# A graph and expert kernel on one core: ACT and VectorE take the first expert step of each slot before the next pack's coefficients, weights and one-hots

## The chip, the cores and the metric

The kernel runs on one core of one Trainium2 chip. The metric is the device time of one execution in microseconds (us), as the median of several runs. Engines are named as the profile names them: PE is TensorE (PEld its weight loads), DVE is VectorE, ACT is ScalarE, POOL is GpSimd and SP is SyncE. A q behind a name (SPq) is that engine's instruction queue.

## The reference

There are two parts. The first is a graph layer over 6250 nodes of 256 features and 106,250 edges sorted by destination. The second is a mixture of 8 experts, of which every node uses its best two.

```python
h = layernorm(x) @ W_eff.T                       # W with small entries pruned
msg = edge_weight[:, None] * h[src]              # one row per edge
msg = where(norm(msg) < 0.1 * mean_norm and not locked[dst] and src != dst, 0, msg)
x = x + segment_sum(msg, dst) + b
xn = layernorm(layernorm(x)) * gamma + beta
logits = xn @ Wr + br                            # best 2 of 8, softmax over the two
x = x + sum over the two e of w_e * (gelu(xn @ W1[e] + b1[e]) @ W2[e] + b2[e])
```

## The kernel before

**Windows and packs.** The nodes are cut into 49 windows of 128. The edges of a window are two packs of 9 columns of 128 edges each, which makes 98 packs. For each column, POOL gathers 128 rows of h with one indirect DMA (`gather_pack`, 9 per pack). DVE works out the pack's coefficients (`coefs`, six small operations). ACT turns them into 9 tiles of weights (`weigh`, L931). DVE makes a 128x128 one-hot matrix per column from them (`one_hot`, L1231). PE multiplies each with its gathered rows and adds them up (`messages`, L779). The gathered packs lie in a ring of 7 places, so POOL can run some packs ahead.

**After a window.** After each odd pack, DVE adds the messages to x (`sum_window`, L1238) and takes mean and variance. ACT takes the root (L975), DVE the scale (`scale_window`, L1249), and ACT normalises (`normalise`, L940). In the next, even slot PE transposes the window (`turn_window`, L787), ACT copies the result out of PSUM (`save_window`, L947), and PE multiplies it by the router's weights (`route_window`, L797), which stands last in PE's slot.

**Groups and experts.** The windows form six groups of 6, 10, 10, 9, 8 and 6. Two slots after a group's last pack DVE sorts its nodes by expert (`route`, with PE's `count_rows` inside). A few slots later POOL scatters the rows into tiles of 128 nodes with one expert each (`scatter`, L465). SP loads the tiles and W1, and the tiles go through the experts in *steps*. In step j, PE transposes tile j (`turn_rows`, L818), multiplies tile j-1 by W1 (`into_hidden`, L828) and tile j-2 by W2 (`out_of_hidden`, L841). DVE copies the transposed tile j (`keep_rows`, L1323) and finishes tile j-2 (`finish`, L1333). ACT takes the gelu of tile j-1 (`gelu`, L956). Later POOL gathers the results (`gather_outputs`, L479) and DVE adds them (`combine`, L1342), one window per slot.

**Slots.** All engines walk the same 121 slots, each in its own written order, and meet through semaphores only. Slot i holds the messages of pack i and the preparation (`coefs`, `weigh`, `one_hot`) of pack i+1, and a table worked out when the kernel is built (`steps`) says which steps fall into it. Steps of group 0 stand in slots 23 to 33, of group 1 in 38 to 52, of group 2 in 58 to 72, of group 3 in 76 to 89, two per slot. Group 4 has two and three in turn from slot 92 on, with none in slots 97 to 99, and group 5 three per slot from 105. One window is combined in each of the slots 36 to 41, 55 to 64, 75 to 84, and from 92 on except for a gap. The scatters of groups 1 to 4 stand in slots 36, 56, 74 and 90, and the routings they need in slots 33, 53, 71 and 87.

Within a slot with two steps a and b, the written orders before are:

- PE: messages(i); in even slots turn_window; step a; step b; in even slots route_window.
- DVE: coefs(i+1); one_hot for 5 of the 9 columns of pack i+1; keep_rows and finish of step a, then of step b; the other 4 one_hots; in odd slots sum_window; combine; in odd slots scale_window.
- ACT: weigh(i+1); in even slots save_window; gelu of step a; gelu of step b; in odd slots the root and normalise.

## Time and profile before

| | us |
|---|---|
| median of 3 runs | 1688.59 (1688.46 to 1691.41) |
| the profiled execution's own time | 1690.58 |
| its span in the trace | 1688.8 |
| busy in the span: PE / PEld | 1267.3 / 1089.2 |
| busy in the span: POOL | 1100.9 |
| busy in the span: DVE | 939.3 |
| busy in the span: ACT | 728.3 |

The profile is one execution, 2 us above the median of the runs. No engine is busy all the time, so the table alone does not say what bounds the kernel: different stretches have different limits. Times inside the trace are counted from the start of the span.

### The profile page before, as it was taken

The numbers are of one execution on the slowest core, as the hardware profiler recorded it, in microseconds if no ns is written. First come the engines' busy times: TensorE is split into PE (matmuls) and PEld (weight loads), VectorE is DVE, ScalarE is ACT, GpSimd is POOL, SyncE is SP. The second block draws the span as 40 slices with busy tenths as digits, with TensorE's granted clock in tenths as the row PEclk, the third lists the DMA queues.
The fourth block names the chain that finished last, engine by engine and source line by source line (L and its number), as shares of the span: only waits on it lengthen the run. The fifth ranks groups of instructions, "written<-read, shape, count | busy, mean of one in ns | idle before, by whom it ended". The sixth has DMA issues, their size and how long they took to land.

```text
span 1688.8 us, 25309 instructions
## 1 busy us (share of the span) xinstructions
PE 1267.3 (75%) x6960; PEld 1089.2 (64%) x6960; DVE 939.3 (56%) x3001; ACT 728.3 (43%) x1924; POOL 1100.9 (65%) x1123
## 2 busy tenths in 40 slices
PE   5797776776669973699983598986588885789892
PEld 2576665665558862588872477875477774678792
DVE  7779997676635562455553455554455554454233
ACT  5640002554546551366552355653355553542230
POOL 5227787776777637777767777776777777733113
PEclk9985556788889976899996599998699988898996
DMA  9355984449478614788753688863688855766574
GB/s 326 132 150 171 362 276 129 128 126 325 125 233 250 205 65 118 231 256 248 241 147 125 180 254 255 242 205 124 179 250 255 249 169 151 238 205 198 183 246 124
DMA packets 213013, 340.86 MB, mean 202 GB/s; under 512 B 37852, under 2 KB 140707, under 8 KB 211467
## 3 DMA queue, kind: packets, MB, share of 16 engines
q1 hardware_dynamic: 152715, 189.64, 33.9%
q0 software_dynamic: 52608, 142.00, 30.0%
q10 hardware_dynamic: 7552, 7.60, 1.5%
q8 instruction: 59, 0.97, 0.2%
q14 instruction: 79, 0.65, 0.1%
HBM read 263.69 MB, written 81.83 MB: 205 GB/s over the span
## 4 chain that ended last, share of the span: by engine, by line
PE 32%; POOL 22%; DVE 18%; issue 12%; ACT 10%; DMA 4%; ACTq 1%; DVEq 0%; SPq 0%; POOLq 0%
POOL ring L431 14%; PE ps L841 9%; PE ps L779 9%; PE ps L828 8%; ACT keep L931 6%; POOL slot_inputs L465 5%; DVE work L1163 4%; DVE work L1159 3%; PE ps L733 3%; DMA ring<-h_rows,recs 2%; POOL work L479 2%; ACT L956 2%; DVE work L1156 1%; POOL keep L421 1%; ACT work L956 1%
## 5 line engine op out<-in xcount | busy, mean ns | idle before, releaser
L431 POOL DMA_INDIRECT ring<-h_rows,recs x801 | 781.8, 976 | 249.3 <-issue 236.4
L931 ACT ACTIVATE keep<-lockb,coef 128x128 f32<-128x128 f32 x882 | 349.9, 480 | 313.0 <-DVE coef L1224 312.9
L779 PE MATMUL ps<-ring,S 128*128 128x256 f32 x1674 | 425.5, 413 | 24.5 <-DVE S L1231 24.5
L779 PEld LDWEIGHTS ps<-ring,S 128*128 128x128 f32 x1674 | 345.1, 209 | 83.0 <-DVE S L1231 28.1
L1231 DVE SCALAR_TENSOR_TENSOR S<-iota_row,coef,keep 128x128 f32<-128x128 f32 x882 | 293.3, 351 | 86.0 <-ACT keep L931 58.5
L828 PE MATMUL ps<-work,big 128*128 128x128 f32 x2240 | 288.4, 285 | 6.7 <-DMA big<-in_L_ffn_W_dram 5.7
L841 PE MATMUL ps<-big,work 128*128 x1120 | 270.9, 385 | 25.0 <-ACT work L956 23.4
L828 PEld LDWEIGHTS ps<-work,big 128*128 128x128 f32 x2240 | 276.5, 201 | 7.9 <-DMA big<-in_L_ffn_W_dram 6.3
L841 PEld LDWEIGHTS ps<-big,work 128*128 128x128 f32 x1120 | 204.6, 193 | 52.9 <-issue 30.4
L956 ACT ACTIVATE work<-ps,param_cols 128x128 f32<-128x128 f32 x560 | 158.0, 370 | 167.4 <-PE ps L828 166.0
L1333 DVE TENSOR_TENSOR work<-ps,b_b 128x256 f32<-128x256 f32 x140 | 59.4, 424 | 304.7 <-PE ps L841 299.2
L479 POOL DMA_INDIRECT work<-slot_outputs,pos_i x98 | 95.0, 970 | 149.9 <-DVE work L1344 85.2
L751 PE MATMUL ps<-work 128*128 128x147 bf16 x832 | 121.3, 315 | 35.7 <-DVE work L1163 35.7
L465 POOL DMA_INDIRECT slot_inputs<-work,pos_i x98 | 97.6, 996 | 77.4 <-DVEq L1301 48.4
L751 PEld LDWEIGHTS ps<-work 128*128 128x128 bf16 x832 | 99.2, 126 | 57.6 <-DVE work L1163 51.5
L797 PE MATMUL ps<-Wr_scaled,xT 128*128 128x8 f32 x196 | 33.5, 280 | 131.2 <-ACT xT L947 131.2
L797 PEld LDWEIGHTS ps<-Wr_scaled,xT 128*128 128x128 f32 x196 | 34.6, 236 | 137.7 <-ACT xT L947 117.7
L1323 DVE TENSOR_SCALAR work<-ps,param_cols 128x128 f32<-128x128 f32 x280 | 101.1, 402 | 29.1 <-PE ps L818 28.6
L1219 DVE TENSOR_SCALAR coef<-recs 128x9 f32<-128x9 f32 x98 | 18.3, 187 | 165.7 <-DMA ring<-h_rows,recs 157.1
L818 PE MATMUL ps<-ident,big 128*128 128x128 f32 x280 | 57.8, 290 | 67.4 <-DMA big<-slot_inputs 34.0
L818 PEld LDWEIGHTS ps<-ident,big 128*128 128x128 f32 x280 | 37.8, 149 | 85.5 <-issue 39.6
L431 POOL DMA_INDIRECT big<-h_rows,recs_spill x36 | 43.9, 1219 | 68.6 <-issue 68.6
(208 smaller groups left out, 1109.4 us busy)
## 6 DMA issues: line engine op xcount, KB each, us to landing
big<-in_L_ffn_W_dram SPq DMA_DIRECT2D x140, 512.0 KB, 4.8
big<-slot_inputs SPq DMA_DIRECT2D x140, 128.0 KB
slot_outputs<-work SPq DMA_DIRECT2D x140, 128.0 KB
ring<-h_rows,recs POOLq DMA_INDIRECT x801
slot_inputs<-zeros SPq DMA_DIRECT2D x2, 3456.0 KB, 29.0
h_rows<-ring SPq DMA_DIRECT2D x7, 899.5 KB, 5.2
xw<-x_rows SPq DMA_DIRECT2D x49, 128.0 KB
x_rows<-xw SPq DMA_DIRECT2D x49, 128.0 KB, 4.2
```

Source lines behind the costliest of these rows:

```text
L431: g.indirect_dma_start(places[q][:, u, :], None, h_dram, bass.IndirectOffsetOnAxis(ap=idx[:, half * UN + u, 0:1], axis=0)).then_inc(gather ...
L465: g.indirect_dma_start(xs_dram[g_], bass.IndirectOffsetOnAxis(ap=pos_i[0:rows, k, w:w + 1], axis=0), xg[0:rows, w % NXG, :], None).then_in ...
L479: g.indirect_dma_start(y_got[0:rows, w % NXO, k, :], None, ys_dram[g_], bass.IndirectOffsetOnAxis(ap=pos_i[0:rows, k, w:w + 1], axis=0)).t ...
L751: last = pe.matmul(ps[:, 7, 0:3 * WINDOWS], oneB[:, n % 2, t // FINE, :, t % FINE], partA[:, n % 2, t // FINE, :, :, t % FINE].rearrange(" ...
L779: pe.matmul(ps[:, w % 2, 0:D], S[:, t % NS, :], places[place_of[i]][:, u, 0:D], start=(c == 0), stop=(c == COLS - 1)).then_inc(messages_up, 1)
L818: last_one = pe.transpose(ps[:, 2, k * P:(k + 1) * P], xrow[:, n % NXR, k * P:(k + 1) * P], ident[:, :])
L828: last_one = pe.matmul(ps[:, 3 + n % 2, h * P:(h + 1) * P], w1_now[:, n % NW1, k, h * P:(h + 1) * P], xTt[:, n % 2, k, :], start=(k == 0), ...
L841: last_one = pe.matmul(ps[:, 5, 0:D], hidT[:, n % 2, k, :], w2_sb[:, bass.ds(expert * (HC * D) + k * D, D)], start=(k == 0), stop=(k == HC ...
L931: act.activation(keep[:, i % 2, u, :], lockb[:, w % NLOCKB, :], ACT.Identity, scale=coef[:, i % 2, 5, u:u + 1], bias=coef[:, i % 2, 4, u:u ...
L956: last = act.activation(hidT[:, n % 2, k, :], ps[:, 3 + n % 2, k * P:(k + 1) * P], ACT.Gelu, bias=b1T[:, bass.ds(expert * HC + k, 1)])
L1231: dve.scalar_tensor_tensor(S[:, t % NS, :], iota_row[:, :], coef[:, i % 2, 3, u:u + 1], keep[:, i % 2, u, :], ALU.is_equal, ALU.mult).then ...
L1323: last = dve.tensor_scalar(xTt[:, n % 2, k, :], ps[:, 2, k * P:(k + 1) * P], gamma_col[:, k:k + 1], beta_col[:, k:k + 1], ALU.mult, ALU.add)
```

## The change

A function `head(i)` says how many steps of slot i go first: one, or none in the five slots in which DVE routes a group (13, 33, 53, 71, 87) and in slot 99. In every other slot ACT does the gelu of the slot's first step ahead of weigh(i+1), and DVE does keep_rows and finish of the first step ahead of coefs(i+1). The other steps stay where they were. `keep_and_finish` only names the two calls that stood in the loop. The programs of PE, POOL and SP are the same as before.

```diff
+        def head(i):
+
+            return 0 if i - 2 in last_pack else 1
+
@@ ACT
                 for i in range(SLOTS):
+                    for g, j in steps.get(i, ())[:head(i)]:
+                        if 1 <= j <= tiles_of[g]:
+                            gelu(g, j - 1)
                     if i + 1 < PACKS:
                         weigh(i + 1)
...
                     if i % 2 == 0 and 1 <= i // 2 <= WINDOWS:
                         save_window(i // 2 - 1)
-                    for g, j in steps.get(i, ()):
+                    for g, j in steps.get(i, ())[head(i):]:
                         if 1 <= j <= tiles_of[g]:
                             gelu(g, j - 1)
@@ DVE
+                def keep_and_finish(g, j):
+                    if j < tiles_of[g]:
+                        keep_rows(first_tile[g] + j)
+                    if j >= 2:
+                        finish(g, j - 2)
+
...
                 for i in range(SLOTS):
                     ahead = i + 1 < PACKS
+                    for g, j in steps.get(i, ())[:head(i)]:
+                        keep_and_finish(g, j)
                     if ahead:
                         coefs(i + 1)
                         for u in range(5):
...
-                    for g, j in steps.get(i, ()):
-                        if j < tiles_of[g]:
-                            keep_rows(first_tile[g] + j)
-                        if j >= 2:
-                            finish(g, j - 2)
+                    for g, j in steps.get(i, ())[head(i):]:
+                        keep_and_finish(g, j)
                     if ahead:
                         for u in range(5, UN):
                             one_hot(i + 1, u)
```

DVE's instructions around the start of slot 46, an even slot of group 1, before the change. `sc` is the scale of the window just summed, `coef` the coefficients of pack 47, `S` its one-hots; L1323 is keep_rows and L1333 finish of the slot's first step.

```order
L1249 RECIPROCAL sc<-sd 128x1
L1250 SCALAR_TENSOR_TENSOR sc<-mv,sc 128x1
L1219 TENSOR_SCALAR coef<-recs 128x9
L1220 TENSOR_TENSOR coef<-ring,recs 128x9
L1221 SCALAR_TENSOR_TENSOR coef<-coef 128x9
L1222 SCALAR_TENSOR_TENSOR coef<-coef,thr,recs 128x9
L1223 TENSOR_TENSOR coef<-coef,recs 128x9
L1224 TENSOR_TENSOR coef<-recs,coef 128x9
L1231 SCALAR_TENSOR_TENSOR S<-iota_row,coef,keep 128x128 x5
L1323 TENSOR_SCALAR work<-ps,param_cols 128x128 x2
L1333 ISA
L1333 TENSOR_TENSOR work<-ps,b_b 128x256
```

The same place on DVE after the change. The lines have moved by 7: L1330 is keep_rows, L1340 finish, L1226 to L1231 are the coefficients and L1238 the one-hots.

```order
L1256 RECIPROCAL sc<-sd 128x1
L1257 SCALAR_TENSOR_TENSOR sc<-mv,sc 128x1
L1330 TENSOR_SCALAR work<-ps,param_cols 128x128 x2
L1340 ISA
L1340 TENSOR_TENSOR work<-ps,b_b 128x256
L1226 TENSOR_SCALAR coef<-recs 128x9
L1227 TENSOR_TENSOR coef<-ring,recs 128x9
L1228 SCALAR_TENSOR_TENSOR coef<-coef 128x9
L1229 SCALAR_TENSOR_TENSOR coef<-coef,thr,recs 128x9
L1230 TENSOR_TENSOR coef<-coef,recs 128x9
L1231 TENSOR_TENSOR coef<-recs,coef 128x9
L1238 SCALAR_TENSOR_TENSOR S<-iota_row,coef,keep 128x128 x5
```

Keep_rows and finish of the first step stood behind the coefficients and five one-hots, and now stand ahead of them.

ACT's instructions at the same place before: normalise (L940) at the end of slot 45, the nine weights of pack 47 (L931), save_window (L947), and the start of the first step's gelu (L956) with the table that it needs.

```order
L940 ACTIVATE work<-xw,sc 128x256
L931 ACTIVATE keep<-lockb,coef 128x128 x9
L947 COPY xT<-ps 128x256
L956 ISA
L956 ACT_TABLE_LOAD
L956 ACTIVATE work<-ps,param_cols 128x128
```

And after the change, where L944 is normalise, L960 gelu, L935 the weights and L951 save_window:

```order
L944 ACTIVATE work<-xw,sc 128x256
L960 ISA
L960 ACT_TABLE_LOAD
L960 ACTIVATE work<-ps,param_cols 128x128
L960 ISA
L960 ACTIVATE work<-ps,param_cols 128x128
L960 ISA
L960 ACTIVATE work<-ps,param_cols 128x128
L960 ISA
L960 ACTIVATE work<-ps,param_cols 128x128
L935 ACTIVATE keep<-lockb,coef 128x128 x9
L951 COPY xT<-ps 128x256
```

The gelu with its table load went ahead of the weights, and save_window is still directly behind the weights.

## Rows read from the trace of the kernel before

**Rows 1.** the page, chain that ended last: shares of the span by engine

```profile
PE 32%; POOL 22%; DVE 18%; issue 12%; ACT 10%; DMA 4%; ACTq 1%; DVEq 0%; SPq 0%; POOLq 0%
```

**Rows 2.** timeline of POOL at scatters and first gather of outputs (start, us, line, idle before)

```profile
615.63 1.08 POOL L465 DMA_INDIRECT slot_inputs<-work,pos_i  x1 [33.00 <-DVEq L1301]
...
876.09 0.94 POOL L479 DMA_INDIRECT work<-slot_outputs,pos_i  x1 [4.70 <-issue]
...
889.99 1.00 POOL L465 DMA_INDIRECT slot_inputs<-work,pos_i  x1 [0.30 <-issue]
...
1146.30 1.06 POOL L465 DMA_INDIRECT slot_inputs<-work,pos_i  x1 [4.32 <-DVEq L1301]
```

**Rows 3.** windows view, slots 43 to 50: us, busy of the engines, PEclk, DMA share

```profile
751.20:854.00 102.80, 95.43 (x586) 85.50 (x586) 54.19 (x193) 61.71 (x156) 77.99 (x82) 1.00 0.79 239
```

**Rows 4.** timeline of PE, slots 45 and 46 and the start of 47

```profile
776.93 4.14 PE L779 MATMUL ps<-ring,S 128*128 128x256 f32 x18
...
788.38 4.06 PE L779 MATMUL ps<-ring,S 128*128 128x256 f32 x18
793.35 0.44 PE L787 MATMUL ps<-ident,work 128*128 128x128 f32 x2 [0.91 <-ACT work L940]
...
797.36 0.38 PE L818 MATMUL ps<-ident,big 128*128 128x128 f32 x2
...
800.45 1.99 PE L841 MATMUL ps<-big,work 128*128 x8 [0.92 <-ACT work L956]
...
802.63 1.11 PE L779 MATMUL ps<-ring,S 128*128 128x256 f32 x4
```

**Rows 5.** timeline of DVE in slot 45

```profile
778.27 0.17 DVE L1219 TENSOR_SCALAR coef<-recs 128x9 f32<-128x9 f32 x1
...
779.96 1.89 DVE L1231 SCALAR_TENSOR_TENSOR S<-iota_row,coef,keep 128x128 f32<-128x128 f32 x5 [0.56 <-ACT keep L931]
781.77 0.72 DVE L1323 TENSOR_SCALAR work<-ps,param_cols 128x128 f32<-128x128 f32 x2
784.95 0.42 DVE L1333 TENSOR_TENSOR work<-ps,b_b 128x256 f32<-128x256 f32 x1 [2.46 <-PE ps L841]
785.29 0.72 DVE L1323 TENSOR_SCALAR work<-ps,param_cols 128x128 f32<-128x128 f32 x2
...
789.03 1.13 DVE L1231 SCALAR_TENSOR_TENSOR S<-iota_row,coef,keep 128x128 f32<-128x128 f32 x4
790.08 0.41 DVE L1238 TENSOR_TENSOR xw<-xw,ps 128x256 f32<-128x256 f32 x1
```

**Rows 6.** timeline of ACT in slot 46

```profile
794.02 3.58 ACT L931 ACTIVATE keep<-lockb,coef 128x128 f32<-128x128 f32 x9 [0.72 <-DVE coef L1224]
797.50 0.35 ACT L947 COPY xT<-ps 128x256 f32<-128x256 f32 x1
797.87 1.28 ACT L956 ACT_TABLE_LOAD   x1
```

**Rows 7.** timeline of PE at the start of group 1, and slot 62 with a combine before

```profile
686.65 0.69 PE L818 MATMUL ps<-ident,big 128*128 128x128 f32 x2 [6.55 <-DMA big<-slot_inputs]
...
695.78 4.52 PE L779 MATMUL ps<-ring,S 128*128 128x256 f32 x17
...
1015.24 0.44 PE L787 MATMUL ps<-ident,work 128*128 128x128 f32 x2 [1.56 <-ACT work L940]
```

**Rows 8.** timelines of PE and DVE in slots 52 and 53

```profile
870.20 0.44 PE L787 MATMUL ps<-ident,work 128*128 128x128 f32 x2 [0.93 <-ACT work L940]
...
874.76 1.02 PE L797 MATMUL ps<-Wr_scaled,xT 128*128 128x8 f32 x4 [2.36 <-ACT xT L947]
875.64 6.94 PE L779 MATMUL ps<-ring,S 128*128 128x256 f32 x18
...
869.68 0.17 DVE L1219 TENSOR_SCALAR coef<-recs 128x9 f32<-128x9 f32 x1 [0.23 <-DVE sc L1250]
...
878.26 0.23 DVE L1259 TENSOR_TENSOR logits<-ps,br_b 128x80 f32<-128x80 f32 x1
```

## The prediction

> **What bounds the kernel now.** I read the chain that ended last first: PE holds 32% of it, POOL 22%, DVE 18% [rows 1], so no engine bounds the whole, and the chain has to be read by stretches. POOL comes next, since its gathers feed everything: where did it wait? It waited 33.00 us until the scatter of group 1 at 615.63, 4.70 us before the first gather of group 1's outputs at 876.09, nothing beyond its issue gap before the scatter of group 2 at 889.99, and 4.32 us before that of group 3 at 1146.30 [rows 2]. The two scatter waits are for DVE's routing, and the routing comes only when PE and DVE have walked through the slots ahead of it. So wherever PE is late at a routing slot, POOL is late, and the rest follows. Group 2 arrives with hardly any slack.
>
> In the slots with two steps and no combining PE sets the pace. Slots 43 to 50 took 102.80 us with PE busy for 95.43 at full clock [rows 3], that is 25.70 us for a pair of slots. One such pair, slots 45 and 46, shows PE's two waits: 0.91 us for normalise ahead of turn_window (793.35) and 0.92 us for the gelu ahead of the second out_of_hidden (800.45); it ends when the next messages start at 802.63 [rows 4]. In slots that also gather outputs POOL is slower: from 876.09 to 889.99 it issued two output gathers and nine row gathers, 13.90 us, or 27.8 a pair [rows 2].
>
> **The change, worked through one pair.** Nothing is added or removed; waits change places. T is the start of messages(45), 776.93 [rows 4]. PE's own order is unchanged: messages 4.0, then 3.7 per step, so the odd slot takes 11.45 (776.93 to 788.38).
>
> Odd slot. DVE's finish of the first step comes when out_of_hidden allows, 784.95 = T+8.02, and the next instruction follows 0.34 later (785.29) [rows 5]. The coefficients of the next pack now start there, at T+8.36, and not at T+1.34 (778.27). From coefficients to the first one-hot 1.69, to the instruction behind the fifth 3.50 (778.27, 779.96, 781.77) [rows 5]: T+10.05 and T+11.86. The messages of the even slot need their first one-hot at T+11.45, so PE doesn't wait for them. Then keep_rows of the second step (estimate 0.64 from the 0.72 of its row, as neighbours overlap), finish 0.34, four one-hots 1.05 (789.03 to 790.08): sum_window starts at T+13.89; before it was T+13.15 (790.08) [rows 5]. From sum_window to turn_window it takes 3.27 (790.08 to 793.35) [rows 4, 5], hence turn_window at T+17.16 in place of T+16.42: **0.74 later**.
>
> Even slot, counted from turn_window. Transposes and the first step take PE 4.01 (793.35 to 797.36) [rows 4]. Finish comes 0.31 behind that, as in the odd slot, the coefficients 0.34 later: +4.66. Weigh starts 1.16 after the coefficients (an estimate: the first one-hot comes at 1.69, and it waited 0.56 for the first weight), and save_window stands 3.48 behind the start of weigh (794.02 to 797.50) and takes 0.35 [rows 6]. So save_window ends at +9.65. PE has done both steps at +7.75, and now stands in front of route_window until +9.71: **a wait of 1.96 us that did not exist**, because before weigh started 0.67 after turn_window. With 0.36 for route_window the next messages start at +10.07; before it was +9.28 (793.35 to 802.63), with the gelu wait in it. That wait of 0.92 is gone, since the gelu and its table load now come first. Net **0.79 later**.
>
> A pair thus grows by 0.74+0.79 = 1.53 us, to 27.23. A step ahead of everything is good for PE inside the slot, but the whole preparation of the next pack, and save_window behind it on ACT, now hangs on PE's first step, and PE on save_window.
>
> The table for the root fits in: the second gelu of the odd slot ends at T+14.24 now (weigh to T+13.1, gelu 1.14), the load takes 1.28 [rows 6], so the root can start at T+15.52, just ahead of its input at T+15.65.
>
> **PE's clock.** The pauses grow: with combining in the odd slot, 0.65 more lies between sum_window and turn_window (a wait of 1.56 in slot 62 against 0.91 [rows 4, 7]), so PE will stand about 2.3 us there, and 1.96 at route_window. How much is needed for the clock to fall? Pauses of 1.56 kept it. In slot 52 PE stood 0.93 and then 2.36 us, and messages(53) took 6.94 us and not 4.14, at half clock, the 1.2 of its two levels [rows 4, 8]. So a fall cost 2.8 there; between dense steps, where other engines hide some of it, I take 1.7 us (an estimate, between 0 and the 2.8). The new pauses lie between the two rows, nearer to the one that fell where a window is combined. I put 0.85 on a pair with combining (bounds 0 and 1.7) and nothing on one without (bounds 0 and 1.7). The Trainium skill (TensorE: Matmul & The Clock Gate, Part 1: The HAM clock gate) says that half rate is the resting state and that activity releases it; taken at its strictest every pair with such pauses would fall, some twenty-four pairs, and the sum would be some 25 us higher than mine. The rows with 1.56 speak against that.
>
> **Stage by stage.**
> - Group 0 (slots 24 to 33). First half pair +0.79, four pairs +1.53 each: 6.9. In this group the expert table is read on ACT in the odd slots, in front of the root with its slack of 0.1; I put 0.25 per pair on it (an estimate, bounds 0 and 1): 1.0. In the routing slot 33 nothing is put ahead, and DVE comes free earlier against PE: its last one-hots end at +10.2 from turn_window, 0.1 behind the start of the next messages, where they ended 1.7 behind it (788.38 to 790.08, less the 0.3 that an even slot's finish is earlier, so 1.4): -1.3. Routing +6.6, and POOL, already waiting there, is 6.6 later (its wait 33.0 becomes 39.6).
> - Groups 1 and 2 (slots 38 to 56). In slot 38 the tile's rows arrive at 686.65 and the next pack at about the same time; now keep_rows(0) and the second transpose don't wait behind the preparation, and messages(39) starts near 693.6 and not 695.78 [rows 7]: 2.2 won. A pair with combining takes 27.9 now (27.23 and 0.65), equal to POOL's 27.8; through slot 43 I keep 1.4 of the gain. Clock 1.5 pairs, 1.3. Then four pairs: 1.4-1.3-6.1, so 6.0 late at slot 51. Slot 52 has one step and no gelu: its turn_window (870.20) is 6.3 late, and the coefficients of pack 53, at 869.68 so far, now stand behind that step: turn_window at 876.5, transposes and out_of_hidden 2.0, finish 0.65, so 879.2. With five and four one-hots and the next coefficients (3.5, 1.1, 3.5) the routing starts at 887.3 and not 878.26 [rows 8]: 9.0. POOL did not wait there, so it came after the routing was ready; from the length of the routing I take 1.3 after (bounds 0 and 3), so the scatter of 889.99 moves by 7.7. The wait of 4.70 for outputs takes in part of it and is no second price.
> - Group 3 (slots 58 to 74): 2.1 won at the start, seven combining slots that keep POOL's pace and eat up 0.6, clock 3.5 pairs 3.0, three pairs 4.6, routing slot -1.3: 4.8. POOL was waiting 4.32 there [rows 2], so it counts.
> - Group 4 (slots 76 to 90): 2.1 won, clock 4.2, routing slot -1.3; with a slack for POOL like that of group 2 nothing is left.
> - Slots 92 to 97: 2.1 won at the start, two even slots 0.8 each, clock 1.7. In the slots with three steps keep_rows of the second now stands behind five one-hots, and the third transpose waits for it, 1.2 each, twice (bounds 0 and 2): +3.6. From slot 98 on there is no preparation to pass, and the tail is PE's chain of steps as before.
>
> Sum 6.6+7.7+4.8+0+3.6 = 22.7 us. The profiled execution took 1690.58 with a span of 1688.8; it becomes 1713.3. It lies 2.0 above the median of the runs, so I say 1711.3 for the median, 1.3% slower.
>
> **The rivals.**
> - *Faster: the new wait is not there.* If ACT's weigh finished before PE's second step, the 0.92 of the gelu would be won and 0.79 not paid. The point from which it decides: weigh would have to start 1.96 earlier, say because the finish releases DVE sooner than my 4.66. With the starts of groups winning 2 to 5 us (POOL sets the pace there) and 0.9 saved in each of twelve pairs, against 0.74 paid, the time would be about 1688.6-0.2x12-5 = 1681. For: PE's two real waits are exactly those two. Against: the written order. 7%.
> - *No change.* PE's lateness falls where POOL or the scatter waits are slack. It needs the 33 us wait to belong to something else than PE's slots. Against: route starts directly behind DVE's one-hots. 1685.2 to 1692.0. 7%.
> - *The clock holds and the early packs win more.* No clock price takes 6.8 off. Where POOL sets the pace PE could also come 2 us closer to it than I count, in three stages. Together 22.7-6.8-5, about 11: 1697 to 1704. 21%.
> - *The clock falls in most pairs.* 1.7 in each of twenty-four pairs is 41 in place of my 6.8, less what POOL's pace hides, some 10: 1725 to 1745. 12%.
>
> My own case has 53%, with 1703 to 1720 as its range: the stage of groups 1 and 2 at 5 to 10, group 0 at 5 to 9, group 3 at 2 to 6, the rest at 2 to 6.
>
> **Numbers.** This kernel's runs tell about 0.2%, 3.4 us, from no change. The range 1692 to 1727 takes in my case, all of the early-packs case and the lower edge of the clock case; outside are the faster case, the rest of the clock case and nearly all of no change. Faster 0.07, same 0.07, slower 0.86.
>
> **What the changed profile would show.** Right: a new wait of PE at route_window for save_window of about 2 us in every even two-step slot; no wait left for the gelu; turn_window's wait up from 0.9 to about 1.65; the stretch of slots 43 to 50 near 109 us in place of 102.8; POOL's wait before the scatter of group 1 near 39.6. Wrong: route_window without a wait, or a pair still at 25.7, or the clock down in every pair or in none of those with combining, or POOL's waits unchanged although the pairs grew.

## The result, and the profile after

The changed kernel took a median of 1717.75 us (1711.05 to 1721.33, four runs), the kernel before 1689.89 (1688.46 to 1691.41, four runs) on the same chip: a ratio of 1.016, interval 1.0126 to 1.0194. Slower by 1.6%, where 1.3% was forecast. The profiled execution took 1721.33 with a span of 1719.6, 30.8 more than the span of before.

The chain that ended last, of the changed kernel, shares of the span (of before: [rows 1]):

```profile
PE 46%; DVE 20%; ACT 10%; POOL 9%; issue 8%; DMA 3%; ACTq 2%; SPq 1%; DVEq 0%; POOLq 0%
```

PE rose from 32% to 46% and POOL fell from 22% to 9%: in more stretches than before it is PE that ends the chain, and not the gathers. In the changed file the lines of PE, ACT and POOL stand 4 further down than before, those of DVE 7 in the functions spoken of here: turn_window is L791, route_window L801, save_window L951, the weights L935.

Windows view of slots 43 to 50 after (us, then the busy time of PE, PEld, DVE, ACT, POOL, then PEclk, DMA share, GB/s):

```profile
759.40:868.90 109.50, 95.49 (x585) 84.91 (x584) 53.79 (x192) 60.73 (x157) 82.99 (x88) 1.00 0.78 229
```

PE did the same work at the same full clock as in [rows 3] (95.49 against 95.43 us), in 109.50 us and not 102.80. A pair of slots grew from 25.70 to 27.38, and all of that is standing still. Timeline of PE after, slots 45 and 46 and the start of 47 (start, us, engine, line, operation, idle before it):

```profile
786.54 4.14 PE L783 MATMUL ps<-ring,S 128*128 128x256 f32 x18
...
797.98 4.06 PE L783 MATMUL ps<-ring,S 128*128 128x256 f32 x18
803.71 0.44 PE L791 MATMUL ps<-ident,work 128*128 128x128 f32 x2 [1.67 <-ACT work L944]
...
809.73 1.89 PE L845 MATMUL ps<-big,work 128*128 x8
813.44 0.61 PE L801 MATMUL ps<-Wr_scaled,xT 128*128 128x8 f32 x4 [1.82 <-ACT xT L951]
813.90 1.33 PE L783 MATMUL ps<-ring,S 128*128 128x256 f32 x5
```

Against [rows 4]: the wait ahead of turn_window went from 0.91 to 1.67, the 0.92 for the gelu ahead of the second out_of_hidden is gone, and route_window has a wait of 1.82 that wasn't there. DVE after in slot 45:

```profile
794.56 0.42 DVE L1340 TENSOR_TENSOR work<-ps,b_b 128x256 f32<-128x256 f32 x1 [2.89 <-PE ps L845]
794.90 0.16 DVE L1226 TENSOR_SCALAR coef<-recs 128x9 f32<-128x9 f32 x1
...
796.59 1.89 DVE L1238 SCALAR_TENSOR_TENSOR S<-iota_row,coef,keep 128x128 f32<-128x128 f32 x5 [0.56 <-ACT keep L935]
...
800.42 0.42 DVE L1245 TENSOR_TENSOR xw<-xw,ps 128x256 f32<-128x256 f32 x1
```

Before, DVE began the coefficients 1.34 us behind the start of messages [rows 4, 5]; now they stand behind the finish (L1340), 8.36 behind it (794.90 less 786.54), and sum_window (L1245) comes at 13.88 and not 13.15. ACT after in slot 46:

```profile
806.27 1.28 ACT L960 ACT_TABLE_LOAD   x1 [2.61 <-PE ps L832]
807.56 1.14 ACT L960 ACTIVATE work<-ps,param_cols 128x128 f32<-128x128 f32 x4
809.56 3.57 ACT L935 ACTIVATE keep<-lockb,coef 128x128 f32<-128x128 f32 x9 [0.85 <-DVE coef L1231]
813.03 0.35 ACT L951 COPY xT<-ps 128x256 f32<-128x256 f32 x1
```

This is the chain that costs the time. What save_window (L951) copies was turned by PE at 803.71 to 804.15, 8.9 us earlier. It stood behind nine weights, these behind the coefficients on DVE, these behind the finish of PE's first step. Before, the weights began 0.67 behind turn_window [rows 4, 6]; now 5.85 behind it.

The waits of PE between 480 and 1540 us, after (us in total, times, longest):

```profile
PE ps L801 <- ACT xT L951: 135.2, 34, 24.2
PE ps L791 <- ACT work L944: 55.6, 33, 2.5
```

Before (480 to 1512 us, the same slots), the wait of route_window stood there 8 times with 87.5 us, at the starts of groups and in slots with a long wait; some 26 short ones came with the change. Turn_window's waits went from 41.1 us (34 of them) to 55.6 (33). POOL after, at the places of [rows 2]:

```profile
619.98 1.08 POOL L469 DMA_INDIRECT slot_inputs<-work,pos_i  x1 [37.45 <-DVEq L1308]
...
890.77 0.94 POOL L483 DMA_INDIRECT work<-slot_outputs,pos_i  x1 [14.87 <-issue]
...
906.87 1.00 POOL L469 DMA_INDIRECT slot_inputs<-work,pos_i  x1 [2.61 <-DVEq L1308]
...
1170.33 1.06 POOL L469 DMA_INDIRECT slot_inputs<-work,pos_i  x1 [10.65 <-DVEq L1308]
```

The scatter of group 2, which came 0.30 behind its forerunner before, now waits 2.61, and the gather of outputs ahead of it 14.87 in place of 4.70. The scatters come 4.4, 16.9 and 24.0 us later. PE's lateness reaches POOL at each of these routings.

What can't be read from slots 43 to 50 is the clock. PE of the changed kernel in slots 39 and 40, a pair with a combine:

```profile
711.00 4.05 PE L783 MATMUL ps<-ring,S 128*128 128x256 f32 x18
717.54 0.69 PE L791 MATMUL ps<-ident,work 128*128 128x128 f32 x2 [2.49 <-ACT work L944]
...
718.45 3.16 PE L832 MATMUL ps<-work,big 128*128 128x128 f32 x16
```

After a pause of 2.49 us sixteen products took 3.16 us and not 1.95: the granted clock was at the lower of its two levels, 1.2 GHz. Six such spells, of 3.4 us each, stand in the packed slots of the changed kernel, those with two or three steps away from the starts of groups and the routing slots (at 718, 748, 1004, 1035, 1318 and 1506 us). The kernel before has none there. At the starts of groups and around the routings both kernels have spells at half clock.

### The profile page after: what moved, and what is told of

Read it like the earlier page. It is cut to its first block, busy times and chain, and to the rows that moved or that the text cites. A ratio compares the mean times of both kernels' runs of the same rounds, so it can differ in the third digit from the quotient of the medians.

```text
span 1719.6 us, 25309 instructions
## 1 busy us (share of the span) xinstructions
PE 1282.9 (75%) x6960; PEld 1098.8 (64%) x6960; DVE 937.1 (54%) x3001; ACT 725.5 (42%) x1924; POOL 1102.1 (64%) x1123
## 4 chain that ended last, share of the span: by engine, by line
PE 46%; DVE 20%; ACT 10%; POOL 9%; issue 8%; DMA 3%; ACTq 2%; SPq 1%; DVEq 0%; POOLq 0%
PE ps L832 14%; PE ps L783 13%; PE ps L845 11%; ACT keep L935 7%; POOL ring L435 4%; DVE work L1170 4%; DVE work L1166 3%; POOL slot_inputs L469 3%; PE ps L737 3%; PE ps L801 2%; DMA big<-in_L_ffn_W_dram 2%; PE ps L822 2%; DVE S L1238 1%; DVE work L1163 1%; POOL work L483 1%
## 5 line engine op out<-in xcount | busy, mean ns | idle before, releaser
L935 ACT ACTIVATE keep<-lockb,coef 128x128 f32<-128x128 f32 x882 | 349.9, 480 | 269.1 <-DVE coef L1231 269.1
L783 PE MATMUL ps<-ring,S 128*128 128x256 f32 x1674 | 439.9, 424 | 26.7 <-DVE S L1238 26.7
L783 PEld LDWEIGHTS ps<-ring,S 128*128 128x128 f32 x1674 | 355.7, 216 | 89.2 <-DVE S L1238 30.2
L1238 DVE SCALAR_TENSOR_TENSOR S<-iota_row,coef,keep 128x128 f32<-128x128 f32 x882 | 294.5, 352 | 84.9 <-ACT keep L935 58.1
L832 PE MATMUL ps<-work,big 128*128 128x128 f32 x2240 | 294.6, 288 | 11.2 <-DMA big<-in_L_ffn_W_dram 11.2
L832 PEld LDWEIGHTS ps<-work,big 128*128 128x128 f32 x2240 | 282.0, 204 | 13.7 <-DMA big<-in_L_ffn_W_dram 13.4
L960 ACT ACTIVATE work<-ps,param_cols 128x128 f32<-128x128 f32 x560 | 158.7, 364 | 253.9 <-PE ps L832 253.6
L1330 DVE TENSOR_SCALAR work<-ps,param_cols 128x128 f32<-128x128 f32 x280 | 101.6, 405 | 193.4 <-PE ps L822 192.9
L1340 DVE TENSOR_TENSOR work<-ps,b_b 128x256 f32<-128x256 f32 x140 | 59.0, 421 | 255.6 <-PE ps L845 255.1
L801 PE MATMUL ps<-Wr_scaled,xT 128*128 128x8 f32 x196 | 36.6, 296 | 178.9 <-ACT xT L951 178.9
L801 PEld LDWEIGHTS ps<-Wr_scaled,xT 128*128 128x128 f32 x196 | 32.7, 237 | 194.5 <-ACT xT L951 170.5
L1170 DVE TENSOR_TENSOR work<-work 128x784 bf16<-128x784 bf16 x156 | 79.2, 569 | 0.0
```

The costliest lines, as they stand in the source:

```text
L783: pe.matmul(ps[:, w % 2, 0:D], S[:, t % NS, :], places[place_of[i]][:, u, 0:D], start=(c == 0), stop=(c == COLS - 1)).then_inc(messages_up, 1)
L832: last_one = pe.matmul(ps[:, 3 + n % 2, h * P:(h + 1) * P], w1_now[:, n % NW1, k, h * P:(h + 1) * P], xTt[:, n % 2, k, :], start=(k == 0), ...
L935: act.activation(keep[:, i % 2, u, :], lockb[:, w % NLOCKB, :], ACT.Identity, scale=coef[:, i % 2, 5, u:u + 1], bias=coef[:, i % 2, 4, u:u ...
L960: last = act.activation(hidT[:, n % 2, k, :], ps[:, 3 + n % 2, k * P:(k + 1) * P], ACT.Gelu, bias=b1T[:, bass.ds(expert * HC + k, 1)])
L1170: last = dve.tensor_tensor(partA[:, s, :, m], oneA[:, s], fine(w_parts[:, m, at]).unsqueeze(2).to_broadcast([P, F, WINDOWS, FINE]), ALU.mult)
L1238: dve.scalar_tensor_tensor(S[:, t % NS, :], iota_row[:, :], coef[:, i % 2, 3, u:u + 1], keep[:, i % 2, u, :], ALU.is_equal, ALU.mult).then ...
```

## The experiments

Each kernel is compared with runs of the kernel before on the same chip (medians 1690.5 to 1691.9). Slot pairs are taken from the starts of messages(43) and messages(51), divided by four. No kernel leaves work out; where one adds work this is said.

**save_window ahead of the weights.** The suspected link alone: in the changed kernel, ACT does the copy before the first gelu.

```diff
                 for i in range(SLOTS):
+                    if i % 2 == 0 and 1 <= i // 2 <= WINDOWS and i in steps:
+                        save_window(i // 2 - 1)
                     for g, j in steps.get(i, ())[:head(i)]:
...
-                    if i % 2 == 0 and 1 <= i // 2 <= WINDOWS:
+                    if i % 2 == 0 and 1 <= i // 2 <= WINDOWS and i not in steps:
                         save_window(i // 2 - 1)
```

> The changed kernel, but in even slots with steps ACT does save_window first of all, ahead of the first gelu and of weigh. Theory (PE is held at route_window, because save_window stands behind weigh, which now starts only behind the first step): the wait of 1.8 us at route_window goes, a pair falls from 27.35 to about 25.4 us, slightly under the 25.7 of before, and the time comes to about 1690 us (1680 to 1697). Rival (the loss comes from the later sum_window, from PE's clock, or from the late preparation as such): the pair stays above 26.5 and the time above 1705.

Measured 1679.62 (1679.24 to 1680.48), ratio 0.9934, interval 0.9917 to 0.9951. The pair takes 25.28. ACT and then PE of this kernel in slot 46 and the start of 47:

```profile
788.39 0.37 ACT L951 COPY xT<-ps 128x256 f32<-128x256 f32 x1 [0.53 <-PE ps L791]
790.47 1.28 ACT L960 ACT_TABLE_LOAD   x1 [1.71 <-PE ps L832]
...
793.74 3.57 ACT L935 ACTIVATE keep<-lockb,coef 128x128 f32<-128x128 f32 x9 [0.83 <-DVE coef L1233]
```

```profile
787.92 0.44 PE L791 MATMUL ps<-ident,work 128*128 128x128 f32 x2 [1.65 <-ACT work L944]
...
795.66 0.51 PE L801 MATMUL ps<-Wr_scaled,xT 128*128 128x8 f32 x4
```

The weights are as late as in the changed kernel (5.82 behind turn_window), yet route_window no longer waits. So the lateness of the weights costs PE nothing by itself; what costs is the copy behind them. One instruction of 0.35 us, differently placed, is the difference between 1.6% slower and 0.7% faster. The time came out 10 us under the point expected and just under the range. The clock is not what made the difference: five spells of 3.4 us at half clock stand in the packed slots, where the changed kernel has six (at 710, 1010, 1232, 1287 and 1314), and the kernel is 38 us faster all the same.

**The halves of the change apart.** First ACT's half alone (DVE in the old order), then DVE's half alone (ACT in the old order), one execution each. The edit shown is that of the first; the second does the same to ACT's two loops over the steps.

```diff
-                    for g, j in steps.get(i, ())[:head(i)]:
-                        keep_and_finish(g, j)
...
-                    for g, j in steps.get(i, ())[head(i):]:
+                    for g, j in steps.get(i, ()):
                         keep_and_finish(g, j)
```

> ACT's half alone: the first gelu goes ahead of weigh, DVE keeps the order of before. Theory: DVE's five one-hots wait for weigh, which waits for the gelu, and keep_rows of the first step stands behind them, so PE waits some 3 us at the second transpose in each slot. A pair becomes about 31.5 us, and over some 28 pairs, most of which no longer fit under POOL's pace, the time rises to about 1800 us (1770 to 1840). Rival (the gelu is what PE waited for, and any order that has it first helps): at or below the time of the changed kernel.

> DVE's half alone: keep_rows and finish of the first step go ahead of the coefficients, ACT keeps the order of before. Theory: weigh waits for coefficients that come behind finish, the first gelu stands behind weigh, and PE waits for it at the second out_of_hidden, 4 to 5 us per slot. A pair becomes about 35 us, the time about 1900 us (1850 to 1950). Rival (the loss of the full change is DVE's half and ACT's half gives something back): 1720 to 1740.

Measured 1876.53 for ACT's half (pair 34.18) and 1999.32 for DVE's (pair 39.37). DVE and PE of the first kernel in slot 46:

```profile
865.07 1.88 DVE L1238 SCALAR_TENSOR_TENSOR S<-iota_row,coef,keep 128x128 f32<-128x128 f32 x5 [4.61 <-ACT keep L935]
```

```profile
867.73 0.66 PE L822 MATMUL ps<-ident,big 128*128 128x128 f32 x2 [3.90 <-DVE work L1330]
868.18 3.62 PE L832 MATMUL ps<-work,big 128*128 128x128 f32 x16
```

ACT and PE of the second kernel in slot 46:

```profile
905.26 3.57 ACT L935 ACTIVATE keep<-lockb,coef 128x128 f32<-128x128 f32 x9 [5.93 <-DVE coef L1228]
```

```profile
911.68 3.78 PE L845 MATMUL ps<-big,work 128*128 x8 [6.12 <-ACT work L960]
```

In each, one engine has the step first and the other the preparation, so the two wait for one another inside a slot: one-hots for weights behind a gelu, or weights for coefficients behind a finish, and PE for both. The mechanism was as expected, the size larger: both times lie above their ranges (1770 to 1840 and 1850 to 1950). Behind the waits of 3.9 and 6.1 the clock was down in both kernels (3.62 and 3.78 us where full clock gives 1.95 and 1.89). ACT's and DVE's parts only make sense together.

**The head in odd or in even slots only.** The edit shown is that of the first; the second has `i % 2 == 1`.

```diff
-            return 0 if i - 2 in last_pack else 1
+            return 0 if i - 2 in last_pack or i % 2 == 0 else 1
```

> The first step goes ahead in odd slots only. Theory: turn_window comes 0.74 later per pair, and the even slot stays as before with its gelu wait: 26.4 to 26.5 us for a pair without combining, no wait at route_window. Rival (the wait for save_window arises from the odd slots): a wait at route_window of over 1 us.

> The first step goes ahead in even slots only. Theory: turn_window waits 0.9 as before, the gelu wait is gone, and PE waits 1.8 to 2.0 at route_window: 26.5 to 26.6 us for a pair without combining. The two halves in slots add up to the 1.65 of the full change. Rival (one kind of slot holds all of the loss): 25.7 here and 27.3 with odd slots only, or the other way round.

Measured, one execution each: odd only 1702.46, pair 26.43; even only 1712.11, pair 27.00. The even one's stretch holds one fall of the clock, at 787 (slot 45 lasts 12.89 us and not 11.45: 0.36 per pair), without which it is 26.64. So the odd part costs 0.72 per pair (forecast 0.74) and the even part 0.93 (forecast 0.79), together 1.65 of the 1.67 measured. The waits of PE in the second kernel, with the head in even slots only:

```profile
PE ps L801 <- ACT xT L951: 139.3, 35, 24.0
PE ps L791 <- ACT work L944: 43.9, 34, 4.0
```

route_window's waits are those of the whole change, turn_window's nearly those of before. In the odd-only kernel it is the other way round: route_window has 9 waits, as good as before, and turn_window's make 63.7 us. The even-only kernel also has falls of the clock in pairs without combining, that at 787 behind a pause of 1.79 us, where the changed kernel has none.

**Is it PE's clock? Filling the pauses.** The changed kernel with extra work ahead of turn_window: identity transposes into columns of a PSUM bank that nothing else uses at that point; first 4 of them, then 12 behind a combine and 8 elsewhere.

```diff
+                def fill(n):
+                    for _ in range(n):
+                        pe.transpose(ps[:, 2, 256:384], ident[:, :], ident[:, :])
...
                     if i % 2 == 0 and 0 <= w < WINDOWS:
+                        if i in steps:
+                            fill(12 if i - 1 in combine_in else 8)
                         turn_window(w)
```

> The changed kernel, with four transposes of the identity into unused columns of a PSUM bank between the messages and turn_window of every even slot with steps. They take PE about 0.9 us of a pause of 1.7 to 2.5 us and delay nothing. Theory (part of the loss is PE's clock, which fell to half once in most pairs with combining): the half-clock spells at 717.8, 748.5, 1004.5, 1035.3, 1318.6 and 1506.3 of the changed kernel's profile go, about 8 us of them lay on the way, so about 1710 us (1704 to 1713), with less spread between runs. Rival (the clock falls are hidden, and all is the chain over save_window): within 3 us of the changed kernel.

> As the filled pause, whose four transposes took only 0.6 us and left pauses of 1.9 to 2.0 us after which the clock still fell; now twelve (about 1.8 us) ahead of turn_window where a window was combined in the slot before, eight (1.2 us) in the other even slots with steps. The pauses there shrink to 0.7 or less, that at route_window stays at 1.8. Theory (the half-clock spells behind turn_window's pause in combining slots cost about 1.5 us each where they lie on the way): hardly any is left there, and the time is 1708 us (1703 to 1712). Rival (they are hidden under POOL's pace): within 3 us of the changed kernel, 1715 to 1721, though the spells are gone.

Measured 1716.95 (1715.31 to 1719.60) with four, ratio 1.0158, interval 1.0144 to 1.0172; 1717.66 (1711.44 to 1720.51) with twelve and eight, ratio 1.0155, interval 1.0135 to 1.0175. Both missed: neither differs from the changed kernel. PE with four fills, slots 39 and 40:

```profile
716.00 0.60 PE L788 MATMUL ps<-ident 128*128 128x128 f32 x4
718.63 0.44 PE L795 MATMUL ps<-ident,work 128*128 128x128 f32 x2 [2.04 <-ACT work L950]
...
719.12 3.07 PE L836 MATMUL ps<-work,big 128*128 128x128 f32 x16
```

Four fills cover 0.60 us, and after the 2.04 left the clock fell as before. With twelve:

```profile
714.40 1.47 PE L788 MATMUL ps<-ident 128*128 128x128 f32 x12
717.05 0.44 PE L795 MATMUL ps<-ident,work 128*128 128x128 f32 x2 [1.18 <-ACT work L950]
...
717.54 1.95 PE L836 MATMUL ps<-work,big 128*128 128x128 f32 x16
...
726.75 0.61 PE L805 MATMUL ps<-Wr_scaled,xT 128*128 128x8 f32 x4 [1.79 <-ACT xT L957]
727.21 5.82 PE L783 MATMUL ps<-ring,S 128*128 128x256 f32 x18
```

Now the clock stays up behind turn_window, and falls one pause later, behind route_window's 1.79 us: messages take 5.82 us and not 4.14. What these two kernels show is where the fall comes, not what all falls cost. The executions of this kernel lie between 1711 and 1721 us, as those of the changed kernel do.

**The combine behind scale_window.** This takes the extra work off the odd slot's chain.

```diff
-                    for w in combine_in.get(i, ()):
-                        combine(w)
                     if i % 2 == 1 and i < PACKS:
                         scale_window(i // 2)
+                    for w in combine_in.get(i, ()):
+                        combine(w)
```

> The changed kernel, with DVE's combine behind scale_window and not ahead of it. Theory: in pairs with combining turn_window comes 0.65 us earlier and its pause shrinks from 2.5 to 1.8 us, so the clock stays up there; about 3 us from the shorter pairs and 8 from the clock, 1706 us (1699 to 1711). Rival (clock hidden): 1713 to 1716.

Measured 1710.94 (1708.86 to 1716.06), ratio 1.0123, interval 1.0106 to 1.0140. That lies at the upper edge of the range, 5 us above the point, and the interval overlaps with that of the changed kernel (1.0126 to 1.0194), so a gain over the changed kernel is not shown beyond the noise. The pairs did get shorter: of nine with a combine five last 27.3 to 27.7 us and four 28.1 to 29.0; in the changed kernel the nine last 28.0 to 30.7. What the expectation had wrong is the clock. It held behind turn_window's pause of 1.81 us at 718, and fell behind route_window's of 1.79 in the same pair (728); five spells are left in all.

**The other way: shorten ACT's and DVE's chain and leave the step where it was.** Three kernels on the kernel before: sum_window right behind the first step in odd slots; an extra Gelu of 128x1 ahead of the weights in even slots, which draws the table load forward; and both, with the combine behind scale_window. `summed_now` keeps sum_window from being done again at its old place. The third kernel was run first, and the other two take it apart.

```diff
                     for g, j in steps.get(i, ()):
...
+                        if i % 2 == 1 and i < PACKS and not summed_now:
+                            sum_window(i // 2)
+                            summed_now = True
...
@@ ACT
                 for i in range(SLOTS):
+                    if i % 2 == 0 and i in steps:
+                        touch_gelu()
                     if i + 1 < PACKS:
                         weigh(i + 1)
```

> The kernel before with sum_window directly behind the first step in odd slots, and nothing else. Theory (PE's two waits in a pair are worth about their own length): 0.9 to 1.0 us less per pair, 24.7 us, and some 10 us of the 25 that the three edits gave: 1680 us (1676 to 1685). Rival (the gain of the three came from the gelu's table or from combine): within 3 us of the kernel before.

> The kernel before with the tiny Gelu ahead of weigh in even slots with steps, and nothing else. Theory: the table load leaves the way to the gelu, 0.65 to 0.9 us less per pair, 25.0 us: 1682 us (1677 to 1686). Rival (weigh comes later by the load and PE waits for one-hots instead): no gain, within 3 us of the kernel before.

> The kernel before with three edits at the two waits it has: in odd slots DVE does sum_window directly behind the first step, ACT runs one tiny Gelu ahead of weigh in even slots with steps so that the table is there when the gelu comes, and combine stands behind scale_window. Theory: the wait of 0.91 at turn_window goes and 0.65 of the 0.92 at the gelu, a pair falls from 25.7 to about 24.1 us; POOL gets its waits back only as far as it has any (7 us in group 0, 4.7 and 4.3 in the next two, 2 to 3 at the end), so about 1671 us (1662 to 1680). Rival (POOL sets the time, PE's pairs don't): within 3 us of the kernel before.

Measured:

| kernel | median us (range) | ratio to before (interval) | pair |
|---|---|---|---|
| early sum_window | 1671.43 (1670.43 to 1672.44) | 0.9889 (0.9871 to 0.9907) | 23.58 |
| early table | 1682.46 (1680.50 to 1685.06) | 0.9953 (0.9938 to 0.9968) | 25.10 |
| both, combine last | 1665.53 (1664.77 to 1667.38) | 0.9851 (0.9832 to 0.9869) | 23.51 |

The early table is as expected, and the three edits together came inside their range (1671 was the point, 24.1 the pair). The early sum_window alone did twice what I expected of it (1680, a pair of 24.7). PE and ACT of that kernel in slot 46:

```profile
783.02 0.38 PE L787 MATMUL ps<-ident,work 128*128 128x128 f32 x2
...
789.04 1.99 PE L841 MATMUL ps<-big,work 128*128 x8
```

```profile
782.61 3.57 ACT L931 ACTIVATE keep<-lockb,coef 128x128 f32<-128x128 f32 x9 [0.71 <-DVE coef L1224]
786.09 0.35 ACT L947 COPY xT<-ps 128x256 f32<-128x256 f32 x1
786.46 1.28 ACT L956 ACT_TABLE_LOAD   x1
787.75 1.14 ACT L956 ACTIVATE work<-ps,param_cols 128x128 f32<-128x128 f32 x4
```

With the window normalised earlier, turn_window has no wait, and ACT also starts the weights earlier: 0.41 ahead of turn_window, not 0.67 behind it [rows 4, 6]. The gelu is then ready when out_of_hidden wants it. One move took both waits away, and the pair fell by 2.1 us, somewhat more than the 1.83 of the two waits in [rows 4]. PE is now busy for 94.26 of the 94.32 us of slots 43 to 50, so the early table has nothing left to win in them. Windows view of these slots in the kernel with all three edits:

```profile
737.60:831.65 94.05, 93.74 (x586) 85.48 (x585) 54.35 (x192) 61.33 (x160) 71.20 (x76) 1.00 0.84 255
```

And POOL in the same kernel, where [rows 2] has 33.00 and 4.70:

```profile
604.84 1.08 POOL L466 DMA_INDIRECT slot_inputs<-work,pos_i  x1 [23.05 <-DVEq L1307]
...
861.72 0.94 POOL L480 DMA_INDIRECT work<-slot_outputs,pos_i  x1 [0.30 <-issue]
```

PE is busy for 93.74 of 94.05 us. Of POOL's waits of over 1 us ahead of scatters two are left, these 23.05 us and 8.95 at the last group's scatter (1505). POOL sets more of the pace than in the changed kernel (it holds 27% of the chain that ended last, 9% there and 22% in the kernel before). This is the fastest kernel of the study.

**The same with save_window ahead of the weights as well.** The first experiment's edit, on the fastest kernel.

> The three early edits on the kernel before, and save_window ahead of weigh in even slots with steps. Theory: in dense pairs save_window was no longer waited for, so the pair stays at 23.5 us; where POOL sets the pace PE no longer stands at route_window behind a weigh that waits for a gather, which POOL hides. 1664 us (1660 to 1668). Rival (weigh now waits for turn_window and PE for one-hots): 1668 to 1680.

Measured 1667.38 (1665.78 to 1668.12), ratio 0.9868, interval 0.9851 to 0.9885, pair 23.65: no gain, where a small one was expected. In slots 43 to 50 PE does not wait for the copy (three of the four pairs last 23.39 us with and without the edit). Elsewhere its waits for it hardly changed (nine with 103.3 us without the edit, eight with 96.7 with it). The move is worth 2.2% (1679.62 against 1717.75) only where the copy stands last in the chain.

## Why the prediction was right, and which terms were off

**The pair.** Counted from the start of messages(45), turn_window was forecast at 17.16 and came at 17.17; from turn_window to the next messages 10.07 was forecast, 10.19 came. The mechanism, save_window behind the weights behind the coefficients behind the finish, is shown by the first experiment, and the split by the two kernels with the head in one kind of slot. The new wait was 1.82 (1.96 forecast), turn_window's 1.67 (1.65), the gelu's none, slots 43 to 50 took 109.50 (near 109), POOL's wait ahead of the scatter of group 1 37.45 (39.6). The Trainium skill (PSUM — Partial Sum Buffer, Engine vs sequencer instructions) calls the queues of ScalarE, VectorE and GpSimd strict FIFO; by that the trace agrees, with the copy 8.9 us behind its input at 813.03.

**The rivals.** That it gets faster rested on the new wait not being there; it was there. That nothing changes rested on POOL having slack where PE is late; its scatters came 4.4 to 32.5 us later. The starts of groups won 6.9 us in all, not more than the 8.5 forecast. The clock neither held nor fell in every pair: it fell in five of the nine pairs with two steps and a combine, and in none of those without a combine. The price of 6.8 that the third rival takes off is a slip, as the sum itself holds 1.3, 3.0 and 1.7 for the clock, 6.0 in all.

**Stage by stage**, from POOL's shifts at the routings and the starts of messages:

| stage | forecast | measured | what was off |
|---|---|---|---|
| group 0 | 6.6 | 4.4 | messages(33) came 7.9 late, as forecast, but by other terms: its pairs took 27.4 as elsewhere, so nothing went to the expert table (1.0 forecast), and the first half pair cost 1.2, not 0.8; the routing slot gave back 3.6, not 1.3 |
| groups 1 and 2 | 7.7 | 12.5 | slots 39 to 42 lost 5.1, not 2.1; start won 1.5, not 2.2 |
| group 3 | 4.8 | 7.2 | start won 0.3, not 2.1; slots 59 to 70 lost 10.0, not 8.2; routing slot gave back 2.6, not 1.3 |
| group 4 | 0 | 0.4 | start won 2.0 (2.1); slots 77 to 86 lost 3.9, where the forecast has 4.2 for the clock and leaves out its pair without combining |
| slots 92 to 97 | 3.6 | 6.3 | start won 3.1 (2.1); half clock in two messages, not one |

The whole is 30.8 us in the profiled execution against 22.7. That execution is the longest of four; by the medians it is 27.9 (1717.75 less 1689.89).

The pair was right by its mechanism, the sum of the stages in part by luck. The prediction gave ranges for its stages: group 0 at 5 to 9, groups 1 and 2 at 5 to 10, group 3 at 2 to 6, the rest at 2 to 6. In the profiled execution all four lie outside: 4.4 is below, 12.5, 7.2 and 6.7 are above. Their upper bounds add up to 31, and the profiled execution stayed within that only because group 0 missed the other way.

**The mis-sized term is the clock's.** I put 0.85 us on a combining pair. In the changed kernel's profile the combining pairs with a fall took 29.7 to 30.7 us and those without 28.0 to 28.2, some 2 us per fall, against the 1.7 that I took for one. But both pairs of group 1 fell, where I had counted 1.5 pairs at half the price: slots 39 to 42 lost 3.0 more than forecast. In the last stage two messages ran at half clock:

```profile
1460.29 3.79 PE L832 MATMUL ps<-work,big 128*128 128x128 f32 x16 [2.62 <-DMA big<-in_L_ffn_W_dram]
1468.62 1.02 PE L801 MATMUL ps<-Wr_scaled,xT 128*128 128x8 f32 x4 [4.55 <-ACT xT L951]
1469.50 7.01 PE L783 MATMUL ps<-ring,S 128*128 128x256 f32 x18
...
1504.25 0.61 PE L801 MATMUL ps<-Wr_scaled,xT 128*128 128x8 f32 x4 [1.87 <-ACT xT L951]
1504.72 5.82 PE L783 MATMUL ps<-ring,S 128*128 128x256 f32 x18
```

7.01 less 4.14 is 2.9 and 5.82 less 4.14 is 1.7; the 1.7 forecast covered one of the two. Only the second is a new fall. At messages(93) the clock was down already, ahead of the pause of 4.55: the sixteen products at 1460.29 took 3.79 us. This spell, of 17.1 us from 1458.3 on, stands at the start of the group. The kernel before has one of the same length there, from 1430.9 on, which ended as its messages(93) began (1448.12, 4.14 us). In the changed kernel messages(93) begin 20.5 us behind messages(92) and not 24.7, and the spell reaches into them. The keep_rows price in slots with three steps, 1.2 each, was right (waits of 1.12 at 1485.09, in slot 93, and 1.48 in slot 95). That every pair with such pauses would fall is not what the trace shows: slots 43 to 50 kept full clock with pauses of 1.67 and 1.82 such as those of slots 45 and 46. The Trainium skill (TensorE: Matmul & The Clock Gate, Part 1: The HAM clock gate) has half rate as the default that activity releases; taken at its strictest, as the prediction puts it, this would have overstated the loss.

**What stays open.** That a fall costs its pair some 2 us is read from pairs with and without one. What the falls together cost the median isn't settled: filling one pause moved them to the next, and the time stayed. That they explain the spread of 10 us between executions of one kernel, where the kernel before had 3 to 6, was not tested by itself. It fits the profiled executions: six spells in the packed slots at 1721.33 us, five at 1715.50 (four fills), four at 1711.44 (twelve fills), one execution each. Why the routing slots gave back 3.6 and 2.6 us and not 1.3 is open too.

## What to carry to other kernels

When a piece of work is moved ahead of another on an engine that works in order, list what stands *behind* the piece that was passed, and ask who waits for it: here a copy of 0.35 us behind nine weights cost more than the wait that the move took away. Here each wait between steps was cured by moving the short late instruction (a sum, a copy, a table load) forward instead of the long one. So find the chain that ends in the wait and try to shorten it at its first link: the early sum fed two waits. If two engines hand work to each other within a slot, make a new order on both: the halves alone cost 11% and 18%.

## What the runs showed of the hardware that I had not expected

- The length of a pause alone doesn't decide whether PE's clock falls. It fell behind 1.79 (twelve fills, at 727; combine last, at 728; head in even slots only, at 787) and 1.87 us (changed kernel, at 1504), and held behind 1.82 (changed kernel, at 813) and 1.81 us (combine last, at 718).
- ACT's next function starts directly behind a table load: the load at 806.27 takes 1.28 and the gelu starts at 807.56. The Trainium skill (ScalarE: Activation LUTs, What ACT_TABLE_LOAD costs) puts 1283 ns on the load, as here, and some 1380 ns of drain on top. No row here shows a gap for that, neither behind this load nor ahead of that of [rows 6], where the copy ends at 797.85 and the load starts at 797.87.
- The table load of a gelu that needed PE's result waited with it (806.27, behind 2.61 us of idle for PE). A Gelu of one column placed ahead of the weights brought it into time that was free, and made the kernel 0.5% faster.
